# A graph layer on one core: a new order of the small steps around the edge sums

**Profile.** One profiled execution on the slowest core, in us unless ns is written; L12 is line 12 of the kernel. 1 busy time (PEld: TensorE's weight loads), 2 busy tenths in 40 slices (PEclk: granted clock), 3 DMA queues, 4 the chain that ended last, 5 costly groups with the idle time before them and its releaser, 6 DMA issues. The chain is left out here.

```text
span 2130.8 us, 37450 instructions
## 1 busy us (share of the span) xinstructions
PE 1762.5 (83%) x8563; PEld 1307.2 (61%) x8563; DVE 1477.9 (69%) x7931; ACT 831.5 (39%) x2861; POOL 1507.8 (71%) x1582
## 2 busy tenths in 40 slices
PE   1777879998997899889847778898789878987897
PEld 1445556765676577567635545676567656755675
DVE  6777667756776676677536676777677767766774
ACT  0232335334524452454313333543353335433543
POOL 7567677777776776777457777777777677767771
PEclk9788789979999898999868877899899989988998
DMA  7375454545545544554355454545545454544540
GB/s 193 87 142 127 105 141 109 125 107 129 120 112 122 128 109 118 112 126 112 90 141 129 112 129 113 132 117 126 132 128 130 103 133 113 132 105 115 127 117 24
DMA packets 352100, 254.28 MB, mean 119 GB/s; under 512 B 51839, under 2 KB 325753, under 8 KB 351865
## 3 DMA queue, kind: packets, MB, share of 16 engines
q1 hardware_dynamic: 301945, 148.64, 26.9%
q0 software_dynamic: 49920, 103.08, 22.4%
HBM read 239.78 MB, written 11.80 MB: 118 GB/s over the span
## 5 line engine op out<-in xcount | busy, mean ns | idle before, releaser
L611 POOL DMA_INDIRECT planes<-hidden,src_idx x780 | 750.2, 962 | 293.4 <-issue 233.9
L1665 PE MATMUL ps_sum<-planes 128*128 128x260 f32 x3120 | 945.0, 439 | 15.2 <-ACT planes L1988 9.3
L611 POOL DMA_INDIRECT planes<-features,src_idx x676 | 651.4, 964 | 231.1 <-issue 200.8
L1665 PEld LDWEIGHTS ps_sum<-planes 128*128 128x128 f32 x3120 | 602.6, 212 | 167.1 <-ACT planes L1988 57.1
L1105 DVE CUSTOM_DVE_ANT_0 product<-planes,ps_vec 128x256 f32<-128x256 f32 x1560 | 550.6, 417 | 89.0 <-PE ps_vec L1614 83.6
L1988 ACT ACTIVATE planes<-planes,alpha 128x128 f32<-128x128 f32 x1560 | 492.7, 392 | 3.9
L1065 DVE TENSOR_SCALAR planes<-column,rel 128x128 f32<-128x128 f32 x1560 | 320.9, 296 | 1.2
L1952 ACT ACTIVATE window_t<-ps_turns 128x128 f32<-128x128 f32 x120 | 32.8, 273 | 631.2 <-PE ps_turns L1606 619.2
L1641 PE MATMUL ps_chain<-shift_down,run_fwd 128*1 128x128 f32 x240 | 52.8, 307 | 195.9 <-DVE run_bwd L1130 195.4
L2030 ACT ACTIVATE cells<-spare 128x300 f32<-128x300 f32 x104 | 43.8, 421 | 274.1 <-PE spare L1735 273.2
L1149 DVE SCALAR_TENSOR_TENSOR peak_b<-head_pen,ps_chain,peak_a 128x13 f32<-128x13 bf16 (+1 forms) x120 | 28.8, 240 | 164.2 <-PE ps_chain L1648 164.2
(11 more groups left out here) (307 smaller groups left out, 2298.3 us busy)
## 6 DMA issues: line engine op xcount, KB each, us to landing
planes<-edge_attr SPq DMA_DIRECT2D x120, 832.0 KB
planes<-hidden,src_idx POOLq DMA_INDIRECT x780
planes<-features,src_idx POOLq DMA_INDIRECT x676
src_row<-row_table SPq DMA_DIRECT2D x8, 832.0 KB
hot_edges<-edge_attr SPq DMA_DIRECT2D x8, 832.0 KB, 8.3
hidden<-result SPq DMA_DIRECT2D x60, 64.5 KB
window<-x SPq DMA_DIRECT2D x60, 64.0 KB
window<-hidden SPq DMA_DIRECT2D x60, 64.0 KB
```

Of the source, the lines that this page charges most:

```text
L611: nc.gpsimd.indirect_dma_start(planes[:, X_OF[slot], t, 0:width], None, what[0:N, :], bass.IndirectOffsetOnAxis(ap=src_idx[:, slot, t:t + ...
L1665: ins = T.matmul(ps_sum[b][:, 0:S_COLS], planes[:, HOT_OF[slot], t, 0:D], added_of(slot, t), start=t == 0, stop=alone and t == K - 1)
```

**Old kernel.**

| | before |
|---|---|
| median of 3 runs | 2154.09 us |
| profiled execution, its own time | 2132.63 us |
| its span in the profile | 2130.8 us |
| TensorE matmul (PE) busy | 1762.5 us, 83% |
| TensorE weight load (PEld) busy | 1307.2 us, 61% |
| VectorE (DVE) busy | 1477.9 us, 69% |
| GpSimd (POOL) busy | 1507.8 us, 71% |
| ScalarE (ACT) busy | 831.5 us, 39% |
| mean granted TensorE clock | 0.89 |
| moved by DMA | 254.28 MB, 119 GB/s |

**Task.**

```python
for l in range(W.shape[0]):
    hh = h @ W[l]
    rh = r_h @ Wr[l]
    hs = hh[src]
    a = Att[l]
    e = hs @ a[:d] + (hh @ a[d:2 * d])[dst] + rh @ a[2 * d:]
    e = jnp.where(e > 0, e, NEG_SLOPE * e)
    alpha = _segment_softmax(e, dst, n)
    msg = alpha[:, None] * (hs + rh)
    agg = jax.ops.segment_sum(msg, dst, num_segments=n)
    h = jax.nn.relu(agg + hh @ Loop[l])
x = _layernorm(x + h)
```

**Change tried.** It changes the order of steps in a slot, and which slot the steps of an adjacency group are in; no computation is added or removed.

- The window of own nodes of group n + 2 is turned after the third addition, ahead of the means, and scored right after `back_to_columns`, before the last three additions and the carried sum. ScalarE copies it after the fifth weighting, and not ahead of `exps`.
- Building and summing of the adjacency group (`fill`) has three places in a slot (`start`, `rows`, `turned`) instead of two.
- The scoring of an adjacency group goes from slots 6 to 8 to slots 5 to 9: one-hots in 5 and 6, picks in 6 and 7, the 13 products in 7 and 8 at the ends of the slots, the chain of maxima in 9. Its weighting moves to slots 10 and 11 of the same turn, its addition from slot 4 to slot 1.
- `dense_drop` comes after the carried scans of slot 0 instead of ahead of the hots.
- In the first four slots of a layer the rows and columns of the next group come after the sum (before: ahead of its last additions).

```diff
-        TURN_AT, FEATURES_AT, ROWS_AT, COLUMNS_AT, TURNED_AT = 3, 6, 8, 10, 5
+        WINDOW_TURN_AT, TURN_AT, FEATURES_AT, ROWS_AT, COLUMNS_AT = 3, 6, 8, 8, 10
-        DROP_AT, ALPHA_AT, ADD_AT, WINDOW_AT, PICKS_AT, HOTS_AT, SCORE_AT = 0, 1, 4, 5, 6, 7, 8
-        WEIGH_AT = {1: (0, 5), 2: (5, 10), 3: (10, K)}
+        DROP_AT, ALPHA_AT, ADD_AT, WINDOW_AT, CHAIN_AT = 0, 1, 1, 5, 9
+        WEIGH_AT = {10: (0, 7), 11: (7, K)}
+        LOW_HOTS_AT, Z_AT = 5, (6, 7)
+        HOTS_AT = {5: (0, 7), 6: (7, K)}
+        PARTS_D_AT = {7: (0, 7), 8: (7, K)}
+        RUNS_D_AT, DST_D_AT = 8, 6
@@ VectorE, one slot
                             def after_carried():
-                                if step == SCORE_AT and scoring(kind):
+                                if step == CHAIN_AT and scoring(kind):
                                     dense_carried(of_ours)
+                                if step == DROP_AT and building(kind):
+                                    dense_drop(of_built)
+                                cell_factors(built, of_built, next_builds.get("start", ()))
                             if has_before:
                                 inverse_total(n - 1, 1 - slot % 2)
-                            if step == DROP_AT and building(kind):
-                                dense_drop(of_built)
...
+                            if scoring(kind):
+                                if step == LOW_HOTS_AT:
+                                    low_hots(of_ours)
+                                if step in HOTS_AT:
+                                    dense_hots(ours, of_ours, HOTS_AT[step])
+                                if step in Z_AT:
+                                    picks(ours, of_ours, Z_AT.index(step))
+                                if step in PARTS_D_AT:
+                                    dense_parts(l, ours, of_ours, n + 1, PARTS_D_AT[step])
+                                if step == RUNS_D_AT:
+                                    dense_runs(ours, of_ours)
+                                if step == CHAIN_AT:
+                                    dense_peaks(ours, of_ours)
@@ TensorE, one slot
+                            def window_scores():
+                                if has_window:
+                                    if step - 1 in PARTS_D_AT and scoring(kind):
+                                        pe.wait_ge(part_d_made, K * (of_ours - 1) + PARTS_D_AT[step - 1][1])
+                                    score_window(l, window_slot, n + 2)
...
-                            add_edges(slot, n, range(0, TURN_AT))
+                            add_edges(slot, n, range(0, WINDOW_TURN_AT))
...
+                                turn_window(l, window_round, window_slot, n + 2, not (first and step < 2))
+                            add_edges(slot, n, range(WINDOW_TURN_AT, TURN_AT))
+                            if has_before:
+                                turn_means(n - 1, n + 2 if has_window else (l + 1) * GS)
+                            fill("start")
                             add_edges(slot, n, range(TURN_AT, FEATURES_AT))
                             if has_before:
                                 next_features(l, before, n - 1)
...
+                            rows_last = first and step < LATE_ROWS or last and step == SLOTS - 2
+                            between = has_after and not rows_last
+                            if between:
+                                carry_peaks()
+                                if step == CHAIN_AT and scoring(kind):
+                                    lay_dense_rows(of_ours)
+                                add_edges(slot, n, range(ROWS_AT, COLUMNS_AT))
+                                back_to_columns(after, n + 1)
+                                window_scores()
...
                             ins.then_inc(summed_up, 1)
-                            if has_after and not columns_early:
+                            if has_after and rows_last:
+                                carry_peaks()
                                 back_to_columns(after, n + 1)
+                                window_scores()
...
                             fill("turned")
-                            if has_window:
-                                turn_window(l, window_round, window_slot, n + 2, has_before)
                             if has_after:
                                 peak_rise(after, n + 1, False)
```

More of the change, by code:

```diff
@@ L55 @@
 PLAIN = 2 * RING
+LATE_ROWS = RING
 def split(groups):
@@ L551, in slots_of @@
             return [(step, step % RING, SLOTS // RING * turn + step // RING) for step in range(SLOTS)]
-        DROP_AT, ALPHA_AT, ADD_AT, WINDOW_AT, PICKS_AT, HOTS_AT, SCORE_AT = 0, 1, 4, 5, 6, 7, 8
-        WEIGH_AT = {1: (0, 5), 2: (5, 10), 3: (10, K)}
+        DROP_AT, ALPHA_AT, ADD_AT, WINDOW_AT, CHAIN_AT = 0, 1, 1, 5, 9
+        WEIGH_AT = {10: (0, 7), 11: (7, K)}
         Z_PARTS = ((0, 7), (7, K))
[L557 to L561, removed]
+        LOW_HOTS_AT, Z_AT = 5, (6, 7)
+        HOTS_AT = {5: (0, 7), 6: (7, K)}
+        PARTS_D_AT = {7: (0, 7), 8: (7, K)}
+        RUNS_D_AT, DST_D_AT = 8, 6
+        BUILDS = {1: {"turned": (0,)}, 2: {"start": (1,), "rows": (2,), "turned": (3,)},
+                  3: {"start": (4,), "rows": (5,), "turned": (6,)}, 4: {"start": (7,), "rows": (8,), "turned": (9,)},
+                  5: {"start": (10,), "rows": (11,), "turned": (12,)}}
+        SUMMED = {6: {"start": (0, 5), "rows": (5, 10), "turned": (10, 16)},
+                  7: {"start": (16, 21), "rows": (21, 26), "turned": (26, 32)},
+                  8: {"start": (32, 37), "rows": (37, 42), "turned": (42, BLOCKS)}}
         PARTS_AT, MEANS_AT, RESULT_AT = 9, 10, 11
@@ L854, in body @@
                                 load_dense_rows(l, ours, of_ours)
-                            if step == 10 and scoring(kind):
+                            if step == 9 and scoring(kind):
                                 load_dense_edges(ours, of_ours)
@@ L1220, in low_hots, with dense_hots @@
                                     ALU.is_equal).then_inc(low_hots_made, 1)
-                def dense_hots(d, m):
+                def dense_hots(d, m, tiles):
                     wait_past(dve, edges_d_added, m - 1)
-                    for t in range(K):
+                    for t in range(*tiles):
                         ins = V.tensor_scalar(hot_edges[:, 0, t, 0:D], column[:], of_group(rel, d, t),
@@ L1228, in dense_hots, with dense_parts @@
                     ins.then_inc(hots_d_made, 1)
[L1230 to L1236, removed]
+                def dense_parts(l, d, m, n, tiles):
+                    first, end = tiles
+                    if first == 0:
+                        dve.wait_ge(held_peak_made, l + 1)
+                        V.tensor_copy(joined_peak[:], held_peak[0:1, bass.ds(d, 1)]).then_inc(joined_peak_made, 1)
+                        dve.wait_ge(edges_d_loaded, 16 * m)
+                        dve.wait_ge(dst_d_scored, m)
+                        dve.wait_ge(hots_d_made, len(HOTS_AT) * m)
                     dve.wait_ge(part_made, K * n)
-                    for t in range(K):
-                        if t >= JUNK:
+                    dve.wait_ge(dst_scored, n + 1)
+                    for t in range(first, end):
+                        if t >= first + JUNK:
                             dve.wait_ge(part_d_made, K * (m - 1) + t + 1 - JUNK)
@@ L1243, in dense_parts @@
                                                part_d[:, t:t + 1]).then_inc(part_d_made, 1)
+                    dve.wait_ge(part_d_made, K * (m - 1) + end)
                 def dense_runs(d, m):
@@ L1382, in body @@
                             builds = BUILDS.get(step, {}) if building(kind) else {}
+                            next_builds = BUILDS.get(step + 1, {}) if building(kind) else {}
                             def after_part():
                                 carried_drop(n, slot % 2)
-                                if step == ALPHA_AT and building(kind):
-                                    take_alpha(of_built)
                                 cell_factors(built, of_built, builds.get("rows", ()))
@@ L1398, in before_row @@
                                     residual_sum(l, before[1], before[0])
+                                if step == ALPHA_AT and building(kind):
+                                    take_alpha(of_built)
                                 cell_factors(built, of_built, builds.get("turned", ()))
[L1400 to L1403, removed]
                             def after_carried():
-                                if step == SCORE_AT and scoring(kind):
+                                if step == CHAIN_AT and scoring(kind):
                                     dense_carried(of_ours)
+                                if step == DROP_AT and building(kind):
+                                    dense_drop(of_built)
```

(78 more changed lines are left out.)

6 lines of the change are left out of this document (2 added, 4 removed).

**Effect.** Change in run time: -3.7%.

The changed kernel takes 2073.47 us (median of 4 runs, 2071.75 to 2077.47) against 2150.69 us for the kernel before in the same comparison: 77 us less, ratio 0.9625 with a 95% interval of 0.9555 to 0.9694. Forecast were 2030 us, between 1970 and 2110.

What follows compares the result with a forecast made beforehand. The prediction took TensorE to bound most slots. It summed 65 + 40 + 30 + 15 - 25 = 125 us less, and predicted 2030 us, between 1970 and 2110.

Steps and rivals of the forecast that it cites:

- the waits named: TensorE's for `run_bwd` in slot 8, VectorE's for the drop in slot 0 (28.4 us), both engines' for the window (41.1, 83.6 us).
- the low term: Window turned and scored inside the slot, ahead of the last additions: 30 us gained, against 25 us for its product.
- Taking the adjacency products out of slot 8 and moving the chain of maxima to slot 9: Slot 8 comes from 25.10 us to near 16.5 us: 8.6 us less, 65 us in 8 turns.
- a small toll: Cost in slot 9, called light, of taking in the adjacency chain; no size of its own, 65 us is after it.
- The drop of the adjacency group, taken later in slot 0: Slot 0: VectorE no longer waits for the drop before its hots; 5 us less with the slower clock, 8 x 5 = 40 us.
- The early window: Inside the slot: removes TensorE's waits of 41.1 us and much of VectorE's 83.6 us; only the first on the path, 30 us.
- the product between rows and sum: Where VectorE leads, a window product of about 0.5 us lies there: perhaps 50 slots, a cost of 25 us.
- The rows behind the sums in the layers' first slots: First four slots of a layer: waits for `run_bwd`, the largest of 195.4 us, are partly covered: 15 us.

**Why the prediction was right in direction and range, and too large.**

The forecast was 2030 us, 124 us less than before; measured were 77 us less, 2073.47 for 2150.69 (ratio 0.9625, interval 0.9555 to 0.9694). The time was inside the range of 1970 to 2110. The direction and the waits named were right. Two things were wrong: a floor under the whole sum was left out, and of its terms the largest was sized too high and another too low. That the time still fell in the range is in part luck, as the low term and the missing floor worked against each other.

**The main cause.** The new order removes waits between TensorE and VectorE, and goes on doing so until GpSimd is full. GpSimd issues one gather each 1.25 us (0.94 busy, 0.30 pause), 13 to a group, so 120 groups take 1950 us. In the kernel before it still waited 66.3 us for its indices, in the changed one 0.9 us. With 10 instead of 13 gathers in a group the changed kernel fell by 86 us, to 1987.19, and the one before by 22 us, to 2135.46; between these two the order is worth 148 us. So some 70 us of what the order could give are held back by the gathers; the intervals leave that figure uncertain by about 20 us.

**What the forecast left out.** It read TensorE as the bound ("busy for 16.39 of 16.50 us") and never multiplied out GpSimd's row: 71% busy looked like room. The Trainium skill ("Perfetto Trace Analysis", section What "DMA-bound" means) names as a case of its own the issuing engine whose track is solid with DMA slices. In this trace the solid track still has a pause of 0.30 us behind each slice of 0.94, so solid is some 76% busy, and 71% was near the end. The profile of the kernel before had what was needed: 1560 gathers, busy for 1503.3 us, and pauses by "issue" of 469.4 us. With 5.5 us before the first gather, 37.0 us of waiting for the first layer's result and 41 us behind the last gather that makes 2056 us, an estimate of what no order of the other engines' steps can go much below while these stay. The forecast of 2030 was under it. The changed kernel's span was 2071.1 us.

**Step by step.** Steps are named by their slot, of the twelve that make a turn.

- *Taking the adjacency products out of slot 8 and moving the chain of maxima to slot 9 was worth 65 us.* This step failed. Slots 8 did become 61.5 us shorter in all, but slots 9, where the chain went, became 32.3 us longer, which leaves 29 us; the forecast had called that a small toll. In a slot 9 TensorE waited 1.33 and 2.30 us for VectorE, and the granted clock was 0.71 over that slot. With the products put back in one piece ahead of the score, slots 8 were 36.1 us longer and slots 9 17.4 shorter. That kernel took 2080.64 us, 7 us more and within the intervals; with 10 of 13 gathers it took 26.5 us more than the changed kernel with as few.
- *The drop of the adjacency group, taken later in slot 0, was worth 40 us.* Moved alone into the kernel before, it made that 1.5 to 2.9% faster (33 to 63 us, 2105.44 for 2158.61), and slots 0 were 36 us shorter. The term was right in size, the way to it in part by luck: it was read from one slot 0 of 25.10 us, while the other seven took 17 to 21 us.
- *The early window gives 30 us and costs 25 for the product between rows and sum.* Too low. VectorE's waits for it fell from 83.6 to 7.2 us, TensorE's from 41.1 to 0.7. With the window steps put back at the slot's end, which takes the product out from there too, the kernel lost 47 us with fewer gathers, and 5 us with all of them. So the two terms together were 47 us and not 5; the charge of 25 was not measured by itself.
- *The rows behind the sums in the layers' first slots give 15 us.* They gave 23 us at the start and returned 15 us of them in slot 4, where the order switches back; undone, the kernel took 2079.58 us, which can't be told from the changed one.

Each of the three parts that were undone alone in the changed kernel (products, window, first slots) costs 5 to 7 us by the medians, none of which stands clear of the intervals, though the whole is worth 77: once one engine sets the pace, parts no longer add up. With the ceiling lifted the order is worth 148 us, more than the forecast's sum of 125. So the sum was too large only because the floor was missing from it; its terms together were too small. What stays open: how much of the 32 us in slots 9 could be had with the gathers out of the way, as a slot with more TensorE work was not tried; which part made slots 3 19.4 us shorter; and what the drop is worth with fewer gathers.

**What to carry to other kernels.**

Before summing up the waits that a new order removes, work out for every engine the time at its own steady pace, pauses between its instructions and the stretches before its first and behind its last included; the largest is the floor of the forecast, even for an engine that shows 71% busy (here about 2056 us, where 2030 was forecast). When a change has many parts, undoing one at a time under a ceiling can show each as worth next to nothing (here 5 us for a part worth 47 without it); make the ceiling engine's work smaller in both kernels first, and then undo.

When a step is moved to another slot, count both slots: here one lost 61.5 us and the other gained 32.3, with waits and the lower clock behind them. That a chain of hand-overs between engines does better in a slot where the waiting engine has other work is what the trace suggests; no run tried it.

**What the runs showed of the hardware.**

In a slot 9 of the changed kernel TensorE's granted clock fell to the lower level at 815.2 us, inside the second of two waits of 1.33 and 2.30 us, and stayed there until 835.7; the same line, L1657, took 0.60 us before and 1.01 us behind them. It can't be said that the changed kernel had the lower clock on the whole. The two profiled executions show 0.87 against 0.89, but that of the kernel before was an unusually quick one: 14 later executions of that kernel had 0.869 to 0.883, and four of the changed kernel 0.870 to 0.881.

Gathers of 128 rows kept the same step of 1.25 us from one to the next (the median of each of the ten kernels profiled here), whether 13 or 10 of them made a group and whether GpSimd or another engine was behind. What differed was how many gathers there were, and how long GpSimd waited at the longer steps between some of them.
